# Output product ahead of the side products, and half of a fourth tap away from VectorE in strips 11 to 19

## What was changed

TensorE issues the second output product of the strip before ahead of the two side products, and ScalarE copies it ahead of evacuating them (it did so at the start of the next slot). In strips 11 to 19 the upper four rows of tap 3 are a fourth, half-size product of ScalarE, with a buffer of its own, that GpSimd adds to the upper half of the sum; VectorE's tap 3 then covers the lower four rows alone and is its fifth instead of its first. GpSimd makes its own product (strips 2 to 9) ahead of a residual instead of behind it. The buffer `zt` is gone; what it held lies in a statistics slot of X, so one load waits longer.

```diff
+def halved(n):
+    return 1 if HALVED <= n < HALVED_END else 0          # 11, 20
+
+def own_taps(n):
+    k = summed(n)
+    taps = list(range(k, TAPS))
+    return taps[1:5] + [k] + taps[5:] if halved(n) else taps
...
-        zt = sb("zt", [C, TP])
+        half_product = sb("half_product", [C, TP])
...
+            def half_tap_product(n):
+                i, j, k = n // STRIPS, n % 4, summed(n)
+                dy, dx = k // 3, k % 3
+                eng.wait_ge(base_summed, n - 1)
+                act(rows_of(half_product), xh[:, 8 * j + dy:8 * j + dy + ROWS // 2, dx:dx + W], ACT.Copy,
+                    scale=kk[i % 2][:, TAPS + k:TAPS + k + 1]).then_inc(half_made, 1)
...
             def slot(n):                                  # ScalarE
-                if n >= 2:
-                    copy_out(n - 2, 1)
                 if m >= 1:
                     relu(m - 1, 1)
...
                     for k in range(summed(n + 1) - pool_made(n + 1)):
                         tap_product(n + 1, k)
+                    if halved(n + 1):
+                        half_tap_product(n + 1)
...
                     mish_taps(n)
+                if 1 <= n < N - 1:
+                    copy_out(n - 1, 1)
                 if n + 2 < N:
                     for t in range(2):
                         evacuate_side(n + 2, t)
...
                     layer1(m, 1)                          # TensorE
+                if 1 <= n < N - 1:
+                    product_out(n - 1, 1)
                 if n + 2 < N:
                     for t in range(2):
                         product_side(n + 2, t)
                 if m == 0:
                     layer1(m, 1)
-                if n >= 1:
-                    product_out(n - 1, 1)
...
+                r0 = ROWS // 2 if halved(n) and k == summed(n) else 0     # VectorE
+                V.scalar_tensor_tensor(out=rows_of(tap_y)[:, r0:ROWS],
+                                       in0=xh[:, 8 * j + dy + r0:8 * j + dy + ROWS, dx:dx + W],
...
-                    last = k == summed(n) - 1             # GpSimd
+                    last = k == summed(n) - 1 and not halved(n)
...
+                if halved(n):
+                    eng.wait_ge(half_made, n - HALVED + 1)
+                    eng.wait_ge(part_summed, sums_before(n + 1))
+                    P.tensor_tensor(products[0][:, 0:TP], products[0][:, 0:TP], half_product[:],
+                                    ALU.add).then_inc(base_summed, 1)
```

More of the change, by code:

```diff
@@ L34 @@
 GROUP = 4
+HALVED = 11
+HALVED_END = 20
 EPS = 1e-5
@@ L173, in conv_preact_kernel @@
         pool_products = sem("pool_products")
+        half_made = sem("half_made")
         part_summed = sem("part_summed")
@@ L272, in sums_before @@
         def sums_before(n):
-            return sum(summed(q) - 2 for q in range(1, n))
+            return sum(summed(q) - 2 + halved(q) for q in range(1, n))
         def side_y(n):
@@ L292, in taps_f32 @@
         def taps_f32(i, u):
-            return (taps0 if i == 0 else (wtmp[:], zt[:, 0:3 * C], w1f[:, 0:3 * C]))[u]
+            return (taps0 if i == 0 else (wtmp[:], XS[0][:, 0:3 * C], w1f[:, 0:3 * C]))[u]
         def xh_bank(n, u):
@@ L333, in load_x @@
                         eng.wait_ge(x_squared, STATS - EARLY)
+                        eng.wait_ge(taps_low_ready, 3 * B)
                     if n >= STRIPS + 4:
@@ L1090, in fold_1, with tap @@
                 V.tensor_scalar(lpt[:], lt[:], st["1"]["r"], None, ALU.mult).then_inc(layer1_folded, 1)
-            def tap(n, k):
+            def tap(n, q):
                 i, j = n // STRIPS, n % 4
-                first = k == summed(n)
-                if not first:
-                    eng.wait_ge(tapped, tapped_before(n) + k - summed(n))
+                k = own_taps(n)[q]
+                if q > 0:
+                    eng.wait_ge(tapped, tapped_before(n) + q)
                 elif n == 0:
@@ L1105, in tap @@
                     eng.wait_ge(hidden_ready, min(4 * n + 6, 4 * N))
-                V.scalar_tensor_tensor(out=rows_of(tap_y),
-                                       in0=xh[:, 8 * j + dy:8 * j + dy + 8, dx:dx + W],
+                r0 = ROWS // 2 if halved(n) and k == summed(n) else 0
+                V.scalar_tensor_tensor(out=rows_of(tap_y)[:, r0:ROWS],
+                                       in0=xh[:, 8 * j + dy + r0:8 * j + dy + ROWS, dx:dx + W],
                                        scalar=kk[i % 2][:, TAPS + k:TAPS + k + 1],
-                                       in1=rows_of(products[0] if first else tap_y),
+                                       in1=rows_of(products[0] if q == 0 else tap_y)[:, r0:ROWS],
                                        op0=ALU.mult, op1=ALU.add).then_inc(tapped, 1)
@@ L1185, in _ @@
             V.tensor_scalar(sqx[:, 0:1], early[:, 1:2], float(EARLY * SP), None, ALU.mult).then_inc(early_summed, 1)
+            tap(0, 0)
+            tap_matrices(0, 0, spread_setup[0])
             tap(0, 1)
-            tap_matrices(0, 0, spread_setup[0])
-            tap(0, 2)
             tap_matrices(0, 1, spread_setup[1])
@@ L1196, in slot @@
                 norm_x, norm_1 = s == 11 and build, s == 2 and b >= 1
-                k = max(summed(n), 2)
+                q = 1 if n == 0 else 0
                 if n >= 1:
-                    tap(n, k)
+                    tap(n, q)
                     side_tap(n - 1, 6)
@@ L1202, in slot @@
                     variance("x", b + 1)
-                tap(n, k + 1)
+                tap(n, q + 1)
                 if norm_x:
@@ L1209, in slot @@
                     side_tap(n - 1, 7)
-                tap(n, k + 2)
+                tap(n, q + 2)
                 if n >= 1:
@@ L1214, in slot @@
                     variance("1", b - 1)
-                tap(n, k + 3)
+                tap(n, q + 3)
                 if norm_1:
@@ L1219, in slot @@
                     tap_matrices(b + 1, 2 * (s - 14), small_slot)
-                tap(n, k + 4)
+                tap(n, q + 4)
                 side_tap(n, 1)
@@ L1223, in slot @@
                     newton_square("x", b + 1)
-                tap(n, k + 5)
+                tap(n, q + 5)
                 if norm_x:
@@ L1229, in slot @@
                     scaled_means("x", b + 1)
-                if k == 2:
-                    tap(n, 8)
+                if len(own_taps(n)) > q + 6:
+                    tap(n, q + 6)
                 side_tap(n, 3)
@@ L1375, in slot @@
                 build = b < B - 1
+                if pool_made(n + 1):
+                    tap_product(n + 1)
                 if n >= 2:
                     residual(n - 2, 1)
-                if pool_made(n + 1):
-                    tap_product(n + 1)
                 if 2 <= n < N - 2:
```

## The computation

```python
def _L0_conv_ref(x, w_in, b_in, kg_w1, kg_b1, kg_w2, kg_b2, w_out, b_out):
    xh = conv1x1(x, w_in, b_in)                      # 128 -> 256 channels
    pooled = jnp.mean(xh, axis=(2, 3))
    hcx = relu(pooled @ kg_w1.T + kg_b1)
    kernels = (hcx @ kg_w2.T + kg_b2).reshape(b, c, 3, 3)   # a 3x3 kernel for each image and channel
    y = depthwise_conv3x3(xh, kernels)
    y = y * jnp.tanh(jax.nn.softplus(y))             # Mish
    return conv1x1(y, w_out, b_out)                  # 256 -> 128 channels

def _L1_conv_ref(x, freq_mask, amp_w, amp_b, phase_w, phase_b):
    # FFT over channels, mask, 1x1 products of real and imaginary part, inverse FFT, ReLU
    ...

x = x + _L0_conv_ref(_gn(x), ...)                    # x: 16 x 128 x 128 x 128, f32; _gn: group norm
x = x + _L1_conv_ref(_gn(x), ...)
```

## The kernel as it stood

| | |
|---|---|
| median of 3 runs | 526.7 us (525.81 to 526.85) |
| profiled execution | 525.56 us, span of its slowest core 523.6 us |
| busy: TensorE, VectorE, ScalarE, GpSimd | 463.8, 476.2, 402.9, 336.2 us |
| chain that ended last | TensorE 62%, VectorE 15%, issue 8%, ScalarE 7% |
| full tap of VectorE (L1106) | x171, mean 1284 ns |
| ScalarE's product of a full strip (L480) | x77, mean 1140 ns |
| ScalarE's copy of half a strip (L535) | x62, mean 687 ns; ScalarE idle before it 40.7 us in all, for TensorE |
| GpSimd's sum of a full strip (L1349) | x53, mean 2419 ns |
| GpSimd's sum of half a strip (L1328) | x62, mean 1302 ns |
| output product (four matmuls) in the chain at 302.08 us | 1.72 us |
| start of VectorE's first tap of strip 18 | 292.59 us |

### One profiled run, no edit

How to read it: one execution, slowest core, us unless ns; L and a number is a source line. 1 busy time by engine, 2 the same in 40 slices (tenths; PEclk the granted TensorE clock), 3 DMA queues, 4 the chain that set the end, 5 groups by cost and what they waited for, 6 DMA issues and landing times.

```text
span 523.6 us, 7218 instructions; the slowest of 8 cores (521.6 to 523.6 us)
## 1 busy us (share of the span) xinstructions
PE 463.8 (89%) x2318; PEld 239.8 (46%) x2318; DVE 476.2 (91%) x577; ACT 402.9 (77%) x727; POOL 336.2 (64%) x229
## 2 busy tenths in 40 slices
PE   1008899999999999999999899999999999998995
PEld 1007565665566544454443344444444444444342
DVE  3779999999999999999999999999999999997375
ACT  1315698888888998787888879888888888857664
POOL 0601357777777688868788686888888788763100
PEclk9998999999999999999999899999999999999998
DMA  7995043232334922443344210555555555333897
GB/s 204 330 332 190 1 101 101 60 102 63 97 64 135 266 62 61 101 101 93 89 105 102 61 22 16 101 102 100 101 100 101 101 101 102 46 49 50 138 350 292
DMA packets 19125, 61.45 MB, mean 117 GB/s; under 512 B 2320, under 2 KB 2320, under 8 KB 19088
## 3 DMA queue, kind: packets, MB, share of 16 engines
q1 hardware_dynamic: 12384, 44.96, 27.1%
q0 software_dynamic: 6336, 15.73, 20.5%
q10 hardware_dynamic: 368, 0.30, 0.2%
HBM read 43.16 MB, written 25.17 MB: 130 GB/s over the span
## 4 chain that ended last, share of the span: by engine, by line
PE 62%; DVE 15%; issue 8%; ACT 7%; DMA 4%; SPq 2%; POOL 0%; DVEq 0%; ACTq 0%; POOLq 0%
PE psA L807 22%; PE psOL L863 16%; DVE psY L1106 8%; PE psOL L807 5%; PE psOL L874 4%; DVE psS L1121 4%; DMA X<-in_x_dram 4%; SPq L355 2%; ACT xh L454 2%; PE psY L1021 2%; PE psB L1021 2%; PE psOL L1021 2%; ACT ob L535 2%; PE psB L841 1%; PE psB L842 1%
## 5 line engine op out<-in xcount | busy, mean ns | idle before, releaser
L1106 DVE SCALAR_TENSOR_TENSOR psY<-xh,vectors,psY 128x1024 f32<-128x1024 f32 x171 | 219.5, 1284 | 1.1
L1121 DVE SCALAR_TENSOR_TENSOR psS<-side,vectors,psS 128x512 f32<-128x512 f32 (+2 forms) x256 | 183.3, 716 | 4.7 <-ACT psS L491 1.6
L1328 POOL TENSOR_TENSOR X<-X,ob 128x512 f32<-128x512 f32 x62 | 80.7, 1302 | 90.1 <-ACT ob L535 87.8
L1349 POOL TENSOR_TENSOR zl<-zl 128x1024 f32<-128x1024 f32 x53 | 128.2, 2419 | 7.1 <-ACT zl L480 3.5
L863 PE MATMUL psOL<-wm,packed 128*128 128x512 f32 x252 | 120.2, 600 | 1.4 <-issue 1.3
L807 PE MATMUL psA<-hi,w2p 128*128 128x512 f16 (+7 forms) x324 | 93.4, 353 | 0.0
L807 PE MATMUL psA<-hi,wa 128*128 128x304 f16 (+9 forms) x312 | 85.3, 314 | 0.7 <-POOL wa L1297 0.7
L480 ACT ACTIVATE zl<-xh,vectors 128x1024 f32<-128x1024 f32 x77 | 83.3, 1140 | 3.2 <-DVE psY L1106 2.3
L535 ACT ACTIVATE ob<-psOL,vectors 128x512 f32<-128x512 f32 x62 | 42.6, 687 | 40.7 <-PE psOL L863 40.7
L1323 POOL TENSOR_TENSOR lo<-X,hi 128x1024 f16<-128x1024 f32 x32 | 68.2, 2135 | 6.2 <-ACT hi L572 3.5
L863 PEld LDWEIGHTS psOL<-wm,packed 128*128 128x128 f32 x252 | 45.5, 191 | 39.0 <-issue 34.4
(11 more groups left out here) (220 smaller groups left out, 723.5 us busy)
## 6 DMA issues: line engine op xcount, KB each, us to landing
X<-in_x_dram SPq DMA_DIRECT2D x48, 512.0 KB, 5.5
out_dram<-X SPq DMA_DIRECT2D x31, 512.0 KB, 4.1
out_dram<-X POOLq DMA_DIRECT2D x16, 512.0 KB, 6.3
hi<-in_x_dram POOLq DMA_DIRECT2D x28, 256.0 KB, 5.8
X<-in_w_t_dram SPq DMA_DIRECT2D x2, 640.0 KB, 20.8
X<-in_w_t_dram SPq DMA_DIRECT2D x2, 512.0 KB, 19.7
packed<-in_weights_dram SPq DMA_DIRECT2D x1, 640.0 KB, 20.4
out_dram<-X SPq DMA_DIRECT2D x2, 256.0 KB, 2.8
```

Source lines behind the costliest of these rows:

```text
L1106: V.scalar_tensor_tensor(out=rows_of(tap_y), in0=xh[:, 8 * j + dy:8 * j + dy + 8, dx:dx + W], scalar=kk[i % 2][:, TAPS + k:TAPS + k + 1], ...
L1121: V.scalar_tensor_tensor(out=side_y(n), in0=side[:, 8 * j + dy:8 * j + dy + 8, dx:dx + side_width(n)], scalar=kk[i % 2][:, k:k + 1], in1=s ...
L1328: P.tensor_tensor(half(n, t), half(n, t), ob[:, t, :], ALU.add).then_inc(x1_ready, 1)
L1349: P.tensor_tensor(products[0], products[0], products[k], ALU.add).then_inc(base_summed if last else part_summed, 1)
```

## A guess before measuring

VectorE was taken to bound strips 11 to 17, TensorE from about 288 us. Halving gains 5.1 us, minus 2 for TensorE's limit and GpSimd's sums, plus about 0.7 for filled waits: net 3.7, hence 523.0 us, range 520.3 to 526.0.

## Timing with the edit

The kernel needs nearly the same time, 0.26% more.

The changed kernel takes 527.2 us (median of 11 runs, 526.71 to 528.84) beside 526.21 us for the kernel before (11 runs): a ratio of 1.0026, 95% interval 1.0015 to 1.0037. It became slower by about a quarter of a per cent.

A forecast was written before the change was run, and what follows sets the result against it.

The forecast's parts named there:

- VectorE sets the pace in strips 11 to 17: Strips 11 to 17: VectorE runs its taps back to back, 12.96 us per strip; from about 288 us TensorE takes over.
- The size of the saving: VectorE, strips 11 to 18: half of a 1.29 us tap saves 0.64 us per strip, 5.1 us in eight strips.
- less 2: Strips 13 to 15 near TensorE's limit with extra matmuls, and GpSimd's longer sums, take back 2 us.
- 0.7 for the filled waits: Strips around the hand-over to TensorE: waits filled by the output product going first give back about 0.7 us.
- Little slack, but some: GpSimd, strip shown: with the extra 1.3 us sum it ends near 290.9 us, before VectorE's next first tap at 292.59.
- The output product ahead: TensorE: output product before the side products largely covers the second of the 1.05 and 0.99 us waits for ScalarE's evacuations.
- The way to the other side that was named: ScalarE's later side evacuations delay each next first tap; 0.2 us in 25 strips costs 5 us, 528 us; slower overall 0.10.

## Review

### Why the prediction was wrong

**The main cause.** The forecast was 523.0 us, with a range of 520.3 to 526.0, and the kernel took 527.2. The changed kernel is slow because in strip 19 VectorE's first tap, which reads `xh` and `zl` both from SBUF, begins 0.05 us after GpSimd has begun its cast, and is held until the cast is over: 3.17 us instead of 1.29. TensorE then stands idle for 2.89 us and runs its next four matmuls in 3.52 us instead of 1.9, the granted clock being 0.59 over that stretch. With one wait that keeps GpSimd off this single tap, and no work removed, the period of strip 19 fell from 17.82 to 14.43 us and the kernel took 524.23 us (0.9949 of the kernel before, 0.9924 to 0.9974). The change would have been faster; one collision turned it. With that wait strip 19 still took 0.9 us more than the 13.52 before.

**VectorE sets the pace in strips 11 to 17, so half a tap saved is time saved: the premise fits, the saving did not arrive.** From 184 to 292 us VectorE was busy for 106.30 of 108 us before and 104.03 after, but GpSimd's busy time rose from 87.52 to 100.19 us. The time from the start of ScalarE's Mish of the taps in strip 10 to that in strip 17 was 94.47 us before and 95.27 after, and 95.55 with the halving in the old order. Strips 12 and 14 gained 0.5 and 0.6 us; strips 15 and 17 lost 0.5 and 1.5. The lead of 2.1 us at strip 18 (303.01 against 305.09) came in strip 18 itself, whose period fell from 14.02 to 11.97 us; with the new order alone it was 12.26 us and with the halving alone 14.02, so that gain is the order's. Two readings were off, without effect on the sum: the taps 12.96 us apart are the first taps of strips 16 and 17, not their fifth, and the output product at 302.08 us took 1.73 us, not 1.72.

**The size of the saving: too large.** A half tap was put at 0.65 us; it took 0.75, so a strip saves 0.53 us and eight strips 4.2, not 5.1. From strip 10 to strip 18 the changed kernel needed 107.24 us (195.77 to 303.01) and the kernel before 108.49 (196.60 to 305.09): 1.25 us, where the terms of the sum (5.1 for the halving, less 2, and 0.7 for the filled waits) add up to 3.8. The first taps of strips 15, 16 and 17 were held to 1.93, 1.77 and 2.28 us by GpSimd instructions, which is 2.1 us over the 1.29 us of a free one, and two of them had waited 0.42 and 0.96 us for the longer sums. Each was held by what stands behind the sums on GpSimd: weight differences in 15 and 16, the residual in 17. What one of these costs by itself stays open: with the tap of strip 17 freed as well, that strip's period fell from 15.40 to 14.40 us, but the tap of strip 18 was held instead, and the time did not fall.

**"Little slack, but some" for GpSimd: right in the strip that was read, wrong in others, and the wrong test.** The end of the sums ahead of strip 18's first tap was put at 290.9 us and was 290.93. In strips 15 and 17 there was no slack: VectorE waited for the sums, and GpSimd's share of the chain that ended last rose from 0 to 9%. Strip 17's period was 13.90 us before and with the order alone, and 15.41 us with the halving alone. Above all, what was checked was only whether the sums end before the tap needs them. What GpSimd does while the tap runs was not looked at, and that is the step that failed. The rows to read were there: in the kernel before, the first tap of strip 14 took 2.06 us at 239.02 us where nearly all others took 1.29, and a residual of GpSimd ran from 238.72 to 239.98.

**The output product ahead: the wait was filled, the side effect was missed.** The gaps of 1.05 and 0.99 us ahead of the side products of strip 17's slot, and the slow matmuls behind them (3.28 us for four), went, as forecast. But the earlier product is copied earlier, and so GpSimd's residual and cast start earlier. In the old order GpSimd idled 1.89 us for that copy in slot 19, and the first tap began in this idle time. The order alone, with no tap halved, took 529.69 us (1.0045 of the kernel before, 1.0028 to 1.0062), with 3.17 us for the same tap and 1.96 us for the first tap of strip 12, whose period grew from 14.41 to 16.58 us. The order's own gains were larger than the 0.7 us put for it: 1.8 us in strip 18, as said, and 1.3 us between strips 1 and 10, where the forecast had none (118.26 against 119.54 us).

**The halving alone is no way out.** It took 531.95 us (1.0099, 1.0072 to 1.0125): its extra sum delays a short step behind it on GpSimd, the root of the second normalisation, VectorE waits 1.47 us for it in slot 18 and then meets the cast. With strip 19 left whole in the changed kernel the tap came 0.19 us ahead of GpSimd's residual, took 1.29 us, and the kernel took 523.49 us (0.9928, 0.9903 to 0.9952). That run also took away a sum and shortened the wait for the root, so its gain isn't the collision's alone. Whether the halving is worth anything stays open: the new order without it, and with waits for the first taps of strips 12 and 19, was not run. An estimate from the periods: the order alone took 401.70 us from strip 1's Mish to strip 31's (77.20 to 478.90) and lost 2.17 us in strip 12 and 4.26 in strip 19; without these it would stand at 395.3 us, beside 398.80 in the kernel before and 396.81 in the changed kernel with its one wait.

**The way to the other side that was named: not the one taken.** The side evacuations, now behind the copy, were said to be able to delay every strip by 0.2 us. From strip 21 on the periods of the two kernels agree to within 0.05 us (13.26 and 13.26 at strip 24), so this cost nothing; that its 528 us lay near the measured time is chance.

The page "SBUF — State Buffer" of the Trainium skill, section "Who interferes with whom", says that VectorE and GpSimd share one pair of SBUF ports, that a VectorE instruction with two SBUF inputs contends there with a GpSimd instruction that reads SBUF, and that the second to come blocks for the whole of the first. The traces agree in both directions: the tap held by the cast (3.17 us), and the residual held by the tap (2.22 us instead of 1.27).

### What to carry to other kernels

When VectorE reads two SBUF operands in a step that others wait for, list what GpSimd runs at that moment, before and after the change: idle time of GpSimd there is not slack to be filled but what keeps the step short. A copy that comes earlier on ScalarE can start GpSimd's work earlier and cost more than it saves, so a gain summed per strip must be checked in the strip where extra steps (here the second normalisation) make VectorE late. If the times meet, give the critical instruction its turn with a wait; here that took the changed kernel from 527.2 to 524.2 us.

### What the runs showed of the hardware

- A held instruction shows no idle time: its own duration grows, and a mean over 32 of them hides it (1331 to 1425 ns). Held taps ended about 1.1 us after the end of the instruction that held them: 309.98 after 308.88 us in the changed kernel, 241.08 after 239.98 us in the kernel before.
- A start 0.05 us late cost the whole cast (3.17 us); a start 0.19 us early, with strip 19 left whole, cost the tap nothing and put 0.95 us on GpSimd's residual. In strip 12 of the changed kernel 0.13 us were enough: the tap began at 211.00 us and took 1.29, the residual began at 211.13 and took 2.28.
- The same hold reaches a small operation: folding a 128x128 matrix took 0.28 us in the kernel before and 0.85 to 1.15 us beside a residual of GpSimd. The same section of the Trainium skill counts this kind, a product with a scalar, among those that can take the shared pair; the trace agrees with 0.85 us. The taps whose second operand lies in PSUM kept 1.28 us beside GpSimd's sums.
- After 2.89 us of idle time TensorE ran at a mean granted clock of 0.59 from 315 to 319 us and four matmuls took 3.52 us; after 0.42 us of idle time it kept 1.00 and they took 1.95. The length of one gap does not tell it: behind the gap of 1.84 us at 290.48 us the clock stayed at 1.00 (290 to 294 us), and behind the two gaps of 1.05 and 0.99 us in the kernel before it was 0.60 (291 to 295 us).
